# A cross-attention and mixture-of-experts kernel: score steps of two heads regrouped to four, two sums steps behind each, and PSUM as seven single banks

### What does this kernel compute?

```python
def mha(xq, xk, xv, mask, wq, wk, wv, wo):
    q = jnp.einsum('bsd,ed->bse', xq, wq).reshape(xq.shape[0], -1, H, DK).transpose(0, 2, 1, 3)
    ...
    scores = jnp.einsum('bhqd,bhkd->bhqk', q, k) / jnp.sqrt(jnp.float32(DK))
    scores = jnp.where(mask[:, None, :, :] == 0, NEG, scores)
    attn = jax.nn.softmax(scores, axis=-1)
    out = jnp.einsum('bhqk,bhkd->bhqd', attn, v)
    ...
xn = rmsnorm(x, norm1_w)
h = x + mha(xn, xn, xn, tgt_mask, sa_wq, sa_wk, sa_wv, sa_wo)
hn = rmsnorm(h, norm2_w)
h = h + mha(hn, encoder_output, encoder_output, src_mask, ca_wq, ca_wk, ca_wv, ca_wo)
hn = rmsnorm(h, norm3_w)
return h + moe_ffn(hn, gate_w, exp_w1, exp_w2, sh_w1, sh_w2)
```

### Which lines change?

- An attention beat now has the scores of all four heads of a group for two key tiles, and both waiting WV steps follow it directly.
- The MC steps handle one head in one bank: three chunks of 512 keys for each tile of queries, and a tail of 68 keys for both query tiles in one bank. They are no longer tied to fixed beats: the planner pulls up to four at a time behind a score or self-attention beat when its model says that banks are free, and adds MC beats of their own when they fall behind.
- PSUM is one pool of seven single banks in which the planner places every step, and one bank of sums. Steps that filled two banks (query projection, keys, values, self-attention maxima, output transposes) are cut into single-bank steps; expert outputs, which filled one, are cut by query tile.
- A group's first WV step waits for the copy of the sums of the group just before it, no longer of the one before that.
- The planner has a new cost model (row-group waves, turns between shapes, the granted clock) and new places for the work beside the attention.

The core of the diff:

```diff
 
 BANK = 512
-
-CHUNK = 404
-
-LEAD = 2
-CHUNKS = (0, 399, 798, 1197)
+KEYS = 401
+
+TAIL = 68
+
+CHUNKS = SK // BANK
 EXPERT_SLOTS = 2
 LAST = 2 * B
 
...
+
+BANKS = 7
+DENSE = {"RT": 0.3, "EBT": 0.1, "EBM": 0.1}
 
 BY_READER = {"OPM": ("x_in", "mid", "stored"), "EBM": ("xe",), "ES": ("xe", "comb"), "MC": ("mask",)}
 
 
-LENGTH = (145, 165)
+LENGTH = (145.1, 143.0)
 
 
 class Model:
...
+        self.banks = list(other.banks) if other else [0] * BANKS
...
             done += cost
         queues.append(queue[::-1])
     pending = {id(x) for queue in queues for _, piece in queue for x in piece}
+    pending |= {id(x) for group in plan.groups for x in group} | {id(x) for x in plan.follow}
     out = []
+
+    def put(steps):
+        for x in list(steps):
+            model.add(x)
+            pending.discard(id(x))
+            out.append(x)
+            if x.kind != "MC" and x.beat and x is x.beat[-1]:
+                free = [n for n in range(BANKS) if model.banks[n] <= model.pe + SOON and
+                        not any(n in y.banks for y in x.beat)]
+                more = plan.pull(model, pending, min(MOST, len(free)))
+                x.beat.extend(more)
+                for y in more:
+                    y.beat, y.led = x.beat, True
+                    model.add(y)
+                    pending.discard(id(y))
+                    out.append(y)
+
+    def follow():
+        while plan.follow and (plan.follow[0].kind == "NR" or model.when(plan.follow[0].of["nr"]) <= model.pe + SOON):
+            put([plan.follow.pop(0)])
+
     while any(queues):
+        follow()
         soonest = min(queue[-1][0] for queue in queues if queue)
         best = None
         for which, queue in enumerate(queues):
...
-            model.add(x)
-            pending.discard(id(x))
-        out += piece
+        put(piece)
+        scores = [x for x in piece if x.kind == "SC"]
+        if scores and plan.behind(scores[-1]):
+            follow()
+            steps = plan.pull(model, pending, MOST)
+            if steps:
+                put(beat_of(steps))
     return out
 
 
...
                 steps = []
-                if g < NG:
-                    steps.append(self.put("ms", "MS", "qs ks", l=l, p=p, g=g, j=pair))
+                for j in (pair, pair + 1) if g < NG else ():
+                    steps.append(self.put("ms", "MS", l=l, p=p, g=g, j=j))
+                    steps[-1].of.update(qs=self.at["qs", g // 2], ks=self.at["ks", g // 2])
                     if l:
-                        steps[0].of["mself"] = self.at["mself"]
+                        steps[-1].of["mself"] = self.at["mself"]
                 if g:
                     for j in (2 - pair, 3 - pair):
-                        steps.append(self.put("ss", "SS", "ks", l=l, p=p, g=g - 1, j=j))
+                        steps.append(self.put("ss", "SS", l=l, p=p, g=g - 1, j=j))
                         steps[-1].of["ns"] = self.at["ns", g - 1]
                 out.append(beat_of(steps))
             out += self.pause(1.5)
             if g < NG:
...
-    def move_keys(self, g):
-        return [self.put(("moved", g), "KD", "kl sc", g=g)]
-
-
-
-    def maxima(self, l, p, g):
+    def move_keys(self, t, g):
+        step = self.put(("moved", g), "KD", "kl", g=g)
+        if t >= 0:
+            step.of["sc"] = self.at["sc", g]
+        return [step]
+
+
...
+    def maxima(self, t):
+
+        l, p = t // B, t % 2
+        for g in range(NG):
+            out = [self.put("mc", "MC", l=l, p=p, g=g, i=qt, j=j, c=c, k0=c * BANK, kn=BANK)
+                   for qt in range(QT) for c in range(CHUNKS) for j in (2, 3, 0, 1)]
+            out += [self.put("mc", "MC", l=l, p=p, g=g, j=j, c=CHUNKS, k0=SK - TAIL, kn=TAIL) for j in (2, 3, 0, 1)]
+            out[0].of.update(q=self.at["qc", p, g // 2], moved=self.at["moved", g])
+            if l:
+                out[0].of["mask"] = self.at["mcross", p]
+            out.append(self.put("nr", "NR", "mc", l=l, p=p, g=g))
+            out.append(self.put(("nc", p, g), "NC", "nr", l=l, p=p, g=g))
+            self.groups.append(out)
+
+    def pull(self, model, pending, most, late=False):
 
         out = []
-        for qt, c, j in ((qt, c, j) for qt in range(QT) for c in range(4) for j in (2, 0)):
-            k0 = CHUNKS[c]
-            step = self.put("mc", "MC", l=l, p=p, g=g, i=qt, j=j, c=c, k0=k0)
-            if not out:
-                step.of["q"] = self.at.get(("qc", p))
-                step.of["moved"] = self.at.get(("moved", g))
-                step.of["mask"] = self.at.get(("mcross", p))
-            out.append(step)
+        while len(out) < most and self.groups:
+            x = self.groups[0][0]
+            needs = [y for name, y in x.of.items() if name != "mask"]
+            if any(id(y) in pending for y in x.of.values()):
+                break
+            if not late and any(model.when(y) > model.pe + SOON for y in needs):
+                break
+            out.append(self.groups[0].pop(0))
+            self.pulled += 1
+            if self.groups[0][0].kind == "NR":
+                self.follow += self.groups.pop(0)
         return out
...
-    def maximum_rows(self, l, p, g):
-        return [self.put("nr", "NR", "mc", l=l, p=p, g=g),
-                self.put(("nc", g), "NC", "nr", l=l, p=p, g=g)]
-
-    def scores(self, l, p, g, kp, pair):
+    def behind(self, x):
+
+        steps = QT * HG * CHUNKS + HG
+        return self.pulled < steps * (self.batch * NG + x.g + 1 + (x.i + 1) / (KP - 1.5)) - SLACK
+
+    def scores(self, l, p, g, kp):
 
         kn = P if kp < KP - 1 else SK - 12 * P
-        out = self.waiting.pop(0) if self.waiting and (pair or kp != 1) else []
         steps = []
-        for j in (pair, pair + 1):
-            sc = self.put("sc", "SC", l=l, p=p, g=g, i=kp, j=j, kn=kn, last=kp == KP - 1)
+        for j in range(HG):
+            sc = self.put(("sc", g), "SC", l=l, p=p, g=g, i=kp, j=j, kn=kn, last=kp == KP - 1)
             if kp == j == 0:
-                sc.of["nc"] = self.at.get(("nc", g))
-                sc.of["mask"] = self.at.get(("mcross", p))
+                sc.of["nc"] = self.at["nc", p, g]
+                if l:
+                    sc.of["mask"] = self.at["mcross", p]
             steps.append(sc)
-        if pair:
-            for kt in key_tiles(sc):
-                step = self.make("WV", l=l, p=p, g=g, i=kp, j=kt, kn=kn, last=kt == KT - 1)
-                step.of["sc"] = sc
-                if kt == 0:
-                    step.of["vc"] = self.at.get(("vc", p))
-                if step.last:
-                    self.at["wv"] = step
-                self.waiting.append([step])
-        return out, steps
+        sums, self.waiting = self.waiting, []
+        for kt in key_tiles(sc):
+            step = self.make("WV", l=l, p=p, g=g, i=kp, j=kt, kn=kn, last=kt == KT - 1)
+            step.of["sc"] = sc
+            if kt == 0:
+                step.of["vc"] = self.at["vc", p]
+            if step.last:
+                self.at["wv"] = step
+            self.waiting.append(step)
+        return beat_of(steps) + sums
 
     def attention(self, t):
 
@@ -435,43 +563,34 @@
         out = []
         for g in range(NG):
             for kp in range(KP):
-                ahead = t * NG + g + (1 if kp < KP - LEAD else 2)
-                if (kp - (KP - LEAD)) % KP == 0 and ahead < B * 2 * NG:
-                    self.ahead = self.maxima(ahead // NG // B, ahead // NG % 2, ahead % NG)
-                for pair in (0, 2):
-                    sums, steps = self.scores(t // B, t % 2, g, kp, pair)
-                    count = 2 if kp == 1 else 1
-                    if ahead < B * 2 * NG:
-                        steps += [self.ahead.pop(0) for _ in range(count)]
-                    out += [sums] if sums else []
-                    out.append(beat_of(steps))
-                if kp == KP - LEAD - 1 and ahead < B * 2 * NG:
-                    rows = self.maximum_rows(ahead // NG // B, ahead // NG % 2, ahead % NG)
-                    out.append(rows[0])
-                elif kp == KP - LEAD and ahead - 1 < B * 2 * NG:
-                    out.insert(len(out) - 1, rows[1])
-            if t + 1 < LAST:
-                out += self.move_keys(g)
+                out.append(self.scores(t // B, t % 2, g, kp))
         return out
 
+    def moves(self, t):
+
+        return [self.move_keys(t, g)[0] for g in range(NG)]
+
     def first_maxima(self):
 
-        out = self.maxima(0, 0, 0)
-        out += self.maximum_rows(0, 0, 0)
-        self.ahead = self.maxima(0, 0, 1)
-        return out + [self.ahead.pop(0) for _ in range(2 * LEAD)]
+        out = []
+        while self.groups[0][0].g == 0:
+            out += beat_of(self.pull(self.model, (), MOST, True))
+            if self.follow:
+                out += self.follow
+                self.follow = []
+        for x in out:
+            self.model.add(x)
+        return out
 
...
```

(168 more changed lines are left out.)

327 lines of the change are left out of this document (170 added, 157 removed).

### What did one profiled run look like?

The page is one execution under the profiler, slowest core; times in us unless marked ns, Lnnn a source line. Parts: engine busy times, 40 slices in busy tenths (PEclk is TensorE's granted clock), DMA queues, the critical chain, the costliest instruction groups (busy, mean ns, idle before and its releaser), DMA issues.

```text
span 5166.2 us, 103136 instructions
## 1 busy us (share of the span) xinstructions
PE 4729.2 (92%) x40868; PEld 2724.8 (53%) x41312; DVE 3572.1 (69%) x8383; ACT 2805.6 (54%) x5505; POOL 661.5 (13%) x661
## 2 busy tenths in 40 slices
PE   5988899988999988888899999999999999999998
PEld 2455455555455555545555555555555555555556
DVE  4666666566666666666667777777777777777774
ACT  1565556665566666556655545545454454555554
POOL 1111111011111101112101010110101101011100
PEclk7899888999898999999999999999999999999999
DMA  2122122222122222213322232222322223222221
GB/s 62 36 47 52 39 51 56 53 56 47 36 59 56 61 47 54 44 44 84 80 64 78 68 83 78 74 75 68 84 78 75 69 75 85 78 75 65 78 54 64
DMA packets 167993, 327.11 MB, mean 63 GB/s; under 512 B 25656, under 2 KB 76624, under 8 KB 167520
## 3 DMA queue, kind: packets, MB, share of 16 engines
q1 hardware_dynamic: 167520, 320.49, 25.1%
HBM read 237.40 MB, written 4.19 MB: 47 GB/s over the span
## 4 chain that ended last, share of the span: by engine, by line
PE 72%; DVE 11%; ACT 7%; POOL 3%; issue 3%; SPq 2%; DMA 1%; POOLq 0%
PE sums L810 13%; PE a L781 11%; PE d L886 9%; PE a L874 9%; PE a L773 6%; PE d L794 5%; ACT probs_c L1082 4%; PE d L696 3%; SPq L1190 2%; PE a L723 2%; PE a L756 2%; PE d L716 2%; PE d L729 2%; PE d L848 2%; ACT probs_s L1077 2%
## 5 line engine op out<-in xcount | busy, mean ns | idle before, releaser
L1082 ACT ACTIVATE probs_c<-a 128x512 f32<-128x512 f32 (+1 forms) x3584 | 1833.9, 563 | 1567.8 <-PE a L781 1563.6
L926 DVE CUSTOM_DVE_ANT_0 d<-d,mcross_q 128x404 f32<-128x404 f32 x2048 | 1136.4, 606 | 240.4 <-PE d L794 233.3
L810 PE MATMUL sums<-probs_c,vc 128*32 128x256 f32 x13312 | 1121.9, 410 | 0.2 <-ACT probs_c L1082 0.2
L918 DVE TENSOR_REDUCE chunk_max<-d 128x2 f32<-128x808 f32 x1024 | 995.0, 997 | 140.2 <-PE d L794 134.7
L781 PE MATMUL a<-qc,kc 32*128 32x256 f32 (+1 forms) x6656 | 943.9, 342 | 113.8 <-ACT probs_c L1082 60.7
L794 PE MATMUL d<-kc,qc 32*128 32x404 f32 x4096 | 922.2, 459 | 81.8 <-DVE k_lo L978 22.4
L781 PEld LDWEIGHTS a<-qc,kc 32*128 32x128 f32 (+1 forms) x6656 | 544.4, 187 | 743.1 <-issue 330.7
L874 PE MATMUL a<-xT_e,w_in 128*128 128x256 f32 x2176 | 554.6, 400 | 22.4 <-DMA w_in<-in_experts 17.6
L1063 DVE SCALAR_TENSOR_TENSOR xe<-d,comb,xe 128x128 f32<-128x128 f32 x544 | 165.8, 346 | 564.8 <-PE d L886 564.8
L886 PE MATMUL d<-w_back,hidden 128*128 128x128 f32 x4352 | 544.5, 278 | 1.9 <-DVE chunk_max L926 1.7
L886 PEld LDWEIGHTS d<-w_back,hidden 128*128 128x128 f32 x4352 | 520.9, 193 | 40.2 <-DVE chunk_max L926 15.1
(11 more groups left out here) (158 smaller groups left out, 4374.2 us busy)
## 6 DMA issues: line engine op xcount, KB each, us to landing
w_in<-in_experts SPq DMA_DIRECT2D x272, 256.0 KB, 3.5
w_back<-in_experts SPq DMA_DIRECT2D x272, 256.0 KB, 3.1
kc<-k_hi SPq DMA_DIRECT2D x1024, 50.0 KB
ctxT<-in_ctxT SPq DMA_DIRECT2D x32, 800.5 KB, 5.6
kc<-k_lo SPq DMA_DIRECT2D x512, 50.0 KB
mask_words<-in_mcross SPq DMA_DIRECT2D x32, 800.5 KB
mask_words<-in_mcrossT SPq DMA_DIRECT2D x32, 768.0 KB
out_x<-xe SPq DMA_DIRECT2D x32, 128.0 KB, 2.1
```

Of the source, the lines that this page charges most:

```text
L810: last = pe.matmul(acc[HP * j:HP * j + HP, :], T["vc"][x.p][0:x.kn, v0:v0 + HP], probs_of(T, x)[0:x.kn, j, half:half + S], start=x.j == 0, ...
L918: done = dve.tensor_reduce(T["chunk_max"][:, x.g % 2, x.i, x.j:x.j + 2, x.c], tile[:].rearrange("p (h n) -> p h n", h=2)[:, :, 0:CHUNK], A ...
L926: done = dve.tensor_tensor_reduce(some, some, mask, 1.0, -3e38, ALU.add, ALU.max, T["chunk_max"][:, x.g % 2, x.i, x.j + h, x.c:x.c + 1])
L1082: act.activation(probs_of(T, x)[0:x.kn, x.j, 0:n], tile[0:x.kn, 0:n], ACT.Exp, scale=SCALE).then_inc(M["a_read"], 1)
```

### How fast was the old version?

| | before |
|---|---|
| median of 3 runs | 5146.01 us (5143.44 to 5165.45) |
| profiled execution | 5167.56 us, span 5166.2 us |
| TensorE (PE) busy | 4729.2 us, 92% |
| VectorE (DVE) busy | 3572.1 us, 69% |
| ScalarE (ACT) busy | 2805.6 us, 54% |
| mean granted TensorE clock | 0.95 of full |

### What was expected?

The prediction took TensorE to bound the kernel: 5146 us, less 360 us of attention work, plus 40 us for VectorE and 30 us for layer 0's gaps and clock, gave 4856 us, range 4700 to 5040.

### What happened to the run time?

Faster: a run takes 4.9% less time than it did.

| | before | after |
|---|---|---|
| median | 5144.73 us (5111.49 to 5165.45) | 4887.55 us (4873.83 to 4903.02) |
| profiled span | 5166.2 us | 4872.4 us |
| PE busy, rest of the span | 4729.2 us, 437 us | 4629.5 us, 243 us |
| DVE busy | 3572.1 us | 3616.2 us |

The ratio is 0.9507, with a 95% interval of 0.9449 to 0.9565: 257 us less, or 4.9%.

A forecast was written before the change was run, and what follows sets the result against it.

The forecast's parts named there:

- TensorE sets the pace: Mid-layer, TensorE is the busiest engine, 722.8 and 763.0 of 800 us in layers 0 and 1, so fewer TensorE microseconds shorten the path.
- 360 us off that path: TensorE's attention work on a pair of key tiles falls from 2.00 to 1.6 us, 0.4 us at each of 896 pairs.
- 125 us for the sums: On TensorE, two key tiles' sums back to back take 1.0 us instead of 1.14 us, at each of 896 pairs.
- The step that failed: scores and maxima: On TensorE, full four-head waves fill idle row groups, taking scores and maxima from 0.86 to 0.60 us a pair, 233 us.
- The risk named as strongest: TensorE stands 0.5 us more at each of 896 beats while four exponentials empty four of seven shared banks: 448 us, about 5300 us.
- The forecast charged 40 us: VectorE reads 112 maxima steps a batch instead of 64; hand-overs of 0.07 us add 107 us, 40 us of it exposed.
- 30 us for a lower clock: In layer 0, denser TensorE work leaves more gaps and perhaps a lower clock, costing 30 us.
- 70 us of charges that never came: The forecast's two additions to the path: 40 us for VectorE's maxima reads and 30 us for layer 0's gaps and clock.

### Why was the prediction nearly right in its sum and wrong in its parts?

The forecast was 4856 us (4700 to 5040), and 4887.55 us was measured. That TensorE sets the pace held: its share of the span rose from 92% to 95%, and a batch got shorter by what its steps lost. Where the 360 us off that path would come from did not hold. Point by point:

- **The main cause.** The steps that multiply probabilities by values (the sums) stand in runs of two key tiles where they stood alone, and the score steps behind them no longer wait for banks. From start to start on TensorE a single one takes 0.57 us and a pair 1.00 us. Over a batch, with the waits of the step behind each, they went from 36.9 to 28.9 us in layer 0 and from 30.7 to 25.4 us in layer 1: 16 x (7.9 + 5.3) = 211 us of the 257 us. About 108 us of that are turns between shapes (24 pairs x 0.14 us x 32 batches). 77 us are waits of the score steps for a bank that ScalarE had to empty, 3.7 and 1.1 us a batch before and none after; these belong to the banks and the order rather than to the pairing. What remains, some 26 us, may be the higher clock of layer 0; no run shows it apart.
- **How far that is shown.** That turns cost time is shown: with nearly every pair parted by moving the odd step behind a later one, so that nothing waits longer, the new kernel took 4961.79 us, 74 us more for 675 further runs of sums. That is a net of 98 us lost in layer 1 and 30 us gained in layer 0, where the clock was higher. Parted by moving the even step ahead of its score beat, it took 5132.14 us, 245 us more, of which 171 us are waits for ScalarE (139.8 for exponentials, 31.4 for the copy of the sums) that the move itself made. The forecast had 125 us for the sums (0.14 us at each of 896 pairs of key tiles). Its 0.14 us for a turn was right. But it counted no waits, and four of its 28 pairs a batch hold one key tile only, so that 768 are left.
- **The step that failed: scores and maxima.** The forecast had them fall from 0.86 to 0.60 us a pair of key tiles, 233 us in all, because four heads would fill the row groups that two left idle. In the trace the scores, maxima and masks of the cross-attention went up, from 36.4 to 45.1 us a batch in layer 0 and from 63.1 to 63.7 in layer 1: 149 us lost, or 18 us together with those of the self-attention. The forecast took the idle row groups for waste. In fact the other two heads' maxima ran in them: in the kernel before a beat with two heads' scores and two heads' maxima took 0.43 us, and the maxima, 0.45 us from 3800.41, lasted through the second wave of scores, which began at 3800.63. After, four heads' scores take 0.35 us, but then two maxima steps take 0.32 us behind them, and 956 of 3584 maxima steps stand in beats of their own. What full score waves save, exposed maxima more than give back.
- **What the forecast did not have.** The scores, maxima and masks of the self-attention, now cut into single-bank steps, fell from 17.6 to 10.8 us a batch in layer 0 and from 12.8 to 11.3 in layer 1, with the waits behind them, 133 us in all. Part of this is only moved to the maxima that now stand behind them. The rest of the steps and the experts gained 66 us. The new places of the side work belong here: with the old ones put back the kernel took 5030.02 us, 142 us more. No run undid the cut of the self-attention steps alone, so what it is worth by itself stays open.
- **Four-head beats still matter, in another way.** Cut back to two heads inside the new kernel, with all else in place, it took 5075.67 us, 188 us more, and 5080.95 us with the maxima between the waves: there masks, scores and two maxima steps of four heads take 1.92 us instead of 1.62 us in layer 1. They are not needed to make the pairing pay. Pairing the sums in the old kernel took 5282.03 us, 2.5% slower: its waits for ScalarE's exponentials grew from 79 to 191 us, since with three banks the lone sums step had covered that time. With two-head beats and pairs in the new kernel those waits were about 7 us. Its seven banks are the likely reason; its order and places differ too, and no run took these apart.
- **Banks.** The risk named as strongest (four exponentials must empty four shared banks, 448 us) did not come: among the waits after, the exponentials of the cross-attention cost TensorE under 5 us. Sharing is not why: with three banks kept for VectorE and four for ScalarE, planned anew, these waits were under 2 us. What those two pools cost, 5075.16 us or 188 us more, came with waits for VectorE to read its three banks and with more maxima in beats of their own (in that kernel half of the transposes of attention outputs come after the next batch's first sums are copied, so that some outputs are wrong; the amount of work is the same). With the order unchanged and the banks dealt out in turn, three and four, it took 5712.23 us.
- **VectorE.** The forecast charged 40 us, since VectorE would read more and smaller maxima steps while 77% busy in layer 1. In layer 1 the number of these reads did not change: the kernel before already read each head by itself, 2048 reads of 606 ns in both traces. A batch took VectorE 124.6 us before and 123.6 after there, and 98.1 and 102.5 us in layer 0. So the 40 us had no ground. Over the whole span its busy time grew by 44 us, and TensorE's idle time fell from 437 to 243 us.
- **Clock.** The forecast charged 30 us for a lower clock in layer 0. It went the other way, from 0.90 to 0.96 in the layer 0 window: TensorE was busy 758.5 of 800 us there instead of 722.8. Of its two levels, 1.2 and 2.4 GHz, it had the upper one for longer. An estimate of the size, from mean clock and span of the profiled executions: 5166.2 x 0.050 = 258 us were lost to the lower level before and 4872.4 x 0.030 = 146 us after (idle time at that level counted too), so up to some 110 us of the gain came with the clock. It is spread over all the steps above and is not to be added to them. What raised the clock no run shows by itself.

So the scores and maxima missed by some 380 us, or 250 us if those of the self-attention are counted in, which gained 133 us. The 250 us were made good by 86 us more in the sums, 66 us in the other steps, and 70 us of charges that never came: the range held by luck, by errors that cancelled. The parts are not additive. Undone one at a time they cost 74 to 245 us (sums), 188 us (four heads), 188 us (pool) and 142 us (places), together more than twice the 257 us gained; each needs the others. With the four heads, the pool or the places undone the mean clock was 0.946 to 0.959, against 0.970, so part of those losses goes with the clock.

The Trainium skill, in "TensorEngine Tiling (Array Packing)", section Tiling Modes, says that changing the tiling mode, and not merely the tile, drains TensorE. The trace agrees: a sums step alone costs 0.14 us more than its share of a pair, and 675 further runs cost 0.11 us each. The same page, under Restrictions and Gotchas, says that row tiling raises the pressure on PSUM, as different row tiles write to different banks. Here the scores of four heads fill four of the seven banks; what that costs by itself no run here shows.

### What carries over to other kernels?

Before row groups are called idle, look in the timeline for what else runs in them: here the maxima did, free of charge, and regrouping the scores only moved the cost. Put matmuls of one shape side by side, but only where there are banks enough that TensorE need not wait for them to be emptied: the same pairing made the kernel 2.5% slower with three banks for ScalarE, while in the new kernel with its seven banks parting the pairs cost 74 us. Look at the granted clock before a loss is put down to waits. When several parts are changed at once, undo each one alone in the finished order of steps before saying which of them pays.

### What did the runs show of the hardware?

- Scores of two heads (32 rows each) with nothing beside them take 0.43 us from start to start in two waves, up to a step of another shape; those of four heads, up to such a step, take 0.44 us. Two more heads cost almost nothing.
- Going out of a run of 128x32 matmuls between 32x128 or 128x128 ones costs 0.14 us (0.57 us for one sums step, 1.00 us for two). Going into it costs 0.09 us at the scores before it (0.44 us where sums follow, 0.35 us where maxima follow). A further run of sums cost 0.28 us in layer 1, and 0.11 us as a net over both layers.
- In layer 0, more turns went with a busier TensorE and a higher clock: with the odd sums moved later a batch took 142.7 us at a granted clock of 0.98, against 144.6 us at 0.96. That the clock is the whole reason was not shown.
